# Causal mask of the exact scores: a bf16 matmul into PSUM, or a select on POOL

**Trace summary.** One profiled execution on the slowest core, in us unless ns is written; L12 is line 12 of the kernel. 1 busy time (PEld: TensorE's weight loads), 2 busy tenths in 40 slices (PEclk: granted clock), 3 DMA queues, 4 the chain that ended last, 5 costly groups with the idle time before them and its releaser, 6 DMA issues.

```text
span 2537.9 us, 50244 instructions
## 1 busy us (share of the span) xinstructions
PE 2385.4 (94%) x12980; PEld 1696.7 (67%) x13092; DVE 1484.9 (59%) x3418; ACT 1040.4 (41%) x2131; POOL 1695.4 (67%) x1619
## 2 busy tenths in 40 slices
PE   7889998999899999999987999989998999999998
PEld 6667665766566666666866666657665766666667
DVE  5576645665466646664555665456645666466544
ACT  4334443443434444443433444434343444434433
POOL 5547785677667776776434577847785777667763
PEclk9999998999899999999999999989998999999989
DMA  4000000000000000000100000000000000000001
GB/s 129 0 1 2 1 1 2 1 1 2 2 1 2 1 1 1 1 1 1 50 18 1 1 1 2 1 2 1 1 1 2 2 1 1 1 1 1 1 1 33
DMA packets 11670, 17.86 MB, mean 7 GB/s; under 512 B 496, under 2 KB 10224, under 8 KB 11376
## 3 DMA queue, kind: packets, MB, share of 16 engines
q1 hardware_dynamic: 8448, 8.39, 1.0%
q0 software_dynamic: 1088, 3.67, 0.6%
q10 hardware_dynamic: 1840, 2.36, 0.3%
HBM read 10.22 MB, written 4.19 MB: 6 GB/s over the span
## 4 chain that ended last, share of the span: by engine, by line
PE 72%; issue 14%; POOL 7%; DVE 5%; DVEq 1%; ACT 0%; POOLq 0%; ACTq 0%
PE bank L990 18%; PE bank L975 17%; PE bank L973 11%; PE bank L963 9%; PE bank L938 6%; PE bank L1010 5%; POOL split L465 4%; PE bank L1002 2%; PE bank L949 2%; DVE attnT L797 2%; POOL work L508 1%; DVE recipT L788 1%; DVE recipT L792 1%; PE bank L876 0%; DVE bank L769 0%
## 5 line engine op out<-in xcount | busy, mean ns | idle before, releaser
L508 POOL TENSOR_TENSOR work<-work 128x512 f32<-128x512 f32 x960 | 1257.0, 1312 | 142.8 <-PE bank L1002 55.0
L622 ACT ACTIVATE work<-bank 128x512 f32<-128x512 f32 x1088 | 650.1, 599 | 854.2 <-PE bank L975 408.2
L975 PE MATMUL bank<-split 128*128 128x512 f32 x2176 | 684.4, 396 | 0.0
L766 DVE TENSOR_REDUCE chunk_max<-bank 128x1 f32<-128x512 f32 (+1 forms) x768 | 479.2, 641 | 257.7 <-PE bank L963 253.7
L990 PE MATMUL bank<-work,values 128*64 128x256 f32 x4352 | 529.2, 385 | 0.3 <-ACT work L622 0.3
L973 PE MATMUL bank<-diag,ones_r 128*128 128x512 f32 x1088 | 492.6, 453 | 37.0 <-ACT values L582 12.5
L963 PE MATMUL bank<-split 128*128 128x512 f32 (+2 forms) x1280 | 456.6, 402 | 4.8 <-DVE chunk_max L769 4.6
L975 PEld LDWEIGHTS bank<-split 128*128 128x128 f32 x2176 | 412.6, 190 | 70.2
L990 PEld LDWEIGHTS bank<-work,values 128*64 128x64 f32 x4352 | 287.9, 136 | 198.5 <-issue 54.1
L484 POOL TENSOR_TENSOR rotated<-rope_a,rope_b 128x320 f32<-128x320 f32 x128 | 111.5, 871 | 368.2 <-DVE rope_b L756 367.9
L769 DVE CUSTOM_DVE_ANT_0 bank<-bank,causal 128x384 f32<-128x384 f32 (+3 forms) x512 | 283.6, 563 | 119.3 <-PE bank L963 111.0
(11 more groups left out here) (77 smaller groups left out, 2163.7 us busy)
## 6 DMA issues: line engine op xcount, KB each, us to landing
res<-in_L_attn_hidden_states SPq DMA_DIRECT2D x8, 512.0 KB, 3.7
out<-res SPq DMA_DIRECT2D x8, 512.0 KB, 2.9
wqkv<-in_L_attn_Wq POOLq DMA_DIRECT2D x2, 512.0 KB, 8.8
wout<-in_L_attn_Wo POOLq DMA_DIRECT2D x4, 256.0 KB, 11.1
work<-in_L_ffn_w_gate ACTq DMA_DIRECT2D x1, 768.0 KB, 4.9
work<-in_L_ffn_w_up ACTq DMA_DIRECT2D x1, 768.0 KB, 7.9
work<-in_L_ffn_w_down ACTq DMA_DIRECT2D x1, 768.0 KB, 11.8
cos_t<-rope_cos POOLq DMA_DIRECT2D x1, 512.0 KB, 13.8
```

The lines of the kernel that those rows point to most:

```text
L508: nc.gpsimd.tensor_tensor(row_acc[:, u % 2, :], probsT[:, i % P_SLOTS, :], other, ALU.add).then_inc(added, 1)
L622: nc.scalar.activation(probsT[:, i % P_SLOTS, :], ring_bank[plan.bank(s)][:, :], ACT.Exp).then_inc(exp_done, 1)
L766: nc.vector.tensor_reduce(cell, src, AX_X, ALU.max).then_inc(ring_emptied["dve"], 1)
L975: last = nc.tensor.matmul(sb_, keys[:, part, j * P:(j + 1) * P], queries[:, :, u * P:(u + 1) * P], start=False, stop=(part == 1 and j < u))
```

**Timings so far.**

| | before |
|---|---|
| median time, us (3 runs: 2536.8 to 2537.96) | 2537.53 |
| profiled execution, its own time, us | 2539.77 |
| span of its profile, us | 2537.9 |
| PE busy, us (share) | 2385.4 (94%) |
| PE weight loads busy, us (share) | 1696.7 (67%) |
| POOL busy, us (share) | 1695.4 (67%) |
| DVE busy, us (share) | 1484.9 (59%) |
| ACT busy, us (share) | 1040.4 (41%) |
| mean granted TensorE clock | 0.972 |

**Task.**

```python
def block(x):
    x = x + 0.5 * ffn(layernorm(x))
    x = x + attn(layernorm(x))
    return x + 0.5 * ffn(layernorm(x))

def attn(x):
    q, k, v = rope(x @ Wq), rope(x @ Wk), x @ Wv
    scores = einsum('bkgqd,bkpd->bkgqp', q, k) * D ** -0.5
    scores = where(tril, scores, -1e30)
    probs = softmax(scores)
    return einsum('bkgqp,bkpd->bkgqd', probs, v) @ Wo
```

**Modification.** The mask matmul of the diagonal block is taken out, with its bf16 constants. Exact scores of masked places now go through the exponential as they are. POOL then writes zero over them in the slot, by an affine_select over 128 x 512 fp32 elements in place, once for each unit and pass (128 times in all). It stands in POOL's step ACC of the diagonal block, ahead of the addition, and POOL waits for its end. The new semaphore `cut` also holds back the PV of the diagonal block. For unit 0, where POOL had nothing to add, the select is POOL's only work.

```diff
--- before.py
+++ after.py
@@ -302,9 +302,7 @@
         neg_max = sb("neg_max", [P, DIAG_SLOTS, G], F32)
         ident_r = sb("ident_r", [P, P], F32R)
         ident = ident_r[:, :].bitcast(F32)
-        ident_b = sb("ident_b", [P, P], BF16)
         causal = sb("causal", [P, CHUNK], BF16)
-        causal_kq = sb("causal_kq", [P, G, P], BF16)
         ones = sb("ones", [P, DH], F32)
         ones_r = sb("ones_r", [P, P], F32R)
 
@@ -353,6 +351,7 @@
         stage_lo = sem("stage_lo")
         exp_done = sem("exp_done")
         added = sem("added")
+        cut = sem("cut")
         attn_raw_ready = sem("attn_raw_ready")
         recip_done = sem("recip_done")
         pv_done = sem("pv_done")
@@ -418,18 +417,13 @@
 
             nc.gpsimd.memset(ident, 0.0).then_inc(consts_made, 1)
             nc.gpsimd.memset(causal[:, :], 0.0).then_inc(consts_made, 1)
-            nc.gpsimd.memset(causal_kq[:, :, :], 0.0).then_inc(consts_made, 1)
             nc.gpsimd.memset(ones[:, :], 1.0).then_inc(consts_made, 1)
             nc.gpsimd.memset(minus_half[:, :], -0.5).then_inc(consts_made, 1)
-            pool.wait_ge(consts_made, 5)
+            pool.wait_ge(consts_made, 4)
             nc.gpsimd.affine_select(out=ident_r[:, :], in_=ident, compare_op=ALU.not_equal, fill=1.0, base=0,
                                     pattern=[[-1, P]], channel_multiplier=1).then_inc(idents_made, 1)
             nc.gpsimd.affine_select(out=causal[:, CHUNK - P:CHUNK], in_=causal[:, CHUNK - P:CHUNK], compare_op=ALU.is_ge, fill=MASKED, base=0,
                                     pattern=[[-1, P]], channel_multiplier=1).then_inc(idents_made, 1)
-            nc.gpsimd.affine_select(out=causal_kq[:, :, :], in_=causal_kq[:, :, :], compare_op=ALU.is_ge, fill=MASKED, base=0,
-                                    pattern=[[0, G], [1, P]], channel_multiplier=-1).then_inc(idents_made, 1)
-            pool.wait_ge(idents_made, 3)
-            nc.gpsimd.tensor_copy(ident_b[:, :], ident).then_inc(idents_made, 1)
             nc.gpsimd.tensor_copy(ones_r[:, :].rearrange("p (a n) -> p a n", a=2), ones[:, :].unsqueeze(1).broadcast_to([P, 2, DH])).then_inc(idents_made, 1)
 
 
@@ -451,7 +445,7 @@
             pool.wait_ge(wk_loaded, 16 * DC)
             wk_cols = wqkv[:, :].rearrange("p (a n) -> p a n", n=QKV)[:, :, G * DH:RC]
             nc.gpsimd.tensor_scalar(wk_cols, wk_cols, float(DH) ** -0.5, None, ALU.mult).then_inc(key_scaled, 1)
-            for loop_sem in (rstd_ready, h_lo_ready, stage_lo, rot_ready, added):
+            for loop_sem in (rstd_ready, h_lo_ready, stage_lo, rot_ready, added, cut):
                 pool.sem_inc(loop_sem, LEAD)
 
             def rsqrt(n):
@@ -469,7 +463,7 @@
                     if m == (3 if this is not None else 0) and following is not None:
                         rsqrt(following)
 
-            count = Counts(pool, {k: per_pass[k] for k in ("tile2", "tile3", "block", "acc", "ring")})
+            count = Counts(pool, {k: per_pass[k] for k in ("tile2", "tile3", "unit", "block", "acc", "ring")})
 
             def attention(plan, b, kv, early=None):
 
@@ -497,6 +491,13 @@
 
                         i = s[1]
                         u, j = plan.blocks[i]
+                        if j == u:
+                            pool.wait_ge(exp_done, count("block", i + 1))
+                            pool.sem_inc(pool_step)
+                            row = probsT[:, i % P_SLOTS, :].rearrange("p (h q) -> p h q", h=G)
+                            nc.gpsimd.affine_select(out=row, in_=row, compare_op=ALU.is_ge, fill=0.0, base=0,
+                                                    pattern=[[0, G], [1, P]], channel_multiplier=-1).then_inc(cut, 1)
+                            pool.wait_ge(cut, count("unit", u + 1))
                         if j == 0:
                             continue
                         pool.wait_ge(exp_done, count("block", i + 1))
@@ -836,7 +837,7 @@
                 pe.sem_inc(loop_sem, LEAD)
 
 
-            pe.wait_ge(idents_made, 5)
+            pe.wait_ge(idents_made, 3)
             for i in range(9):
                 w, q = divmod(i, 3)
                 if q == 0:
@@ -973,9 +974,7 @@
                         nc.tensor.matmul(sb_, ones_r[:, :], diag[:, u % DIAG_SLOTS, :, :], start=True, stop=False)
                         for part in range(2):
                             last = nc.tensor.matmul(sb_, keys[:, part, j * P:(j + 1) * P], queries[:, :, u * P:(u + 1) * P],
-                                                    start=False, stop=(part == 1 and j < u))
-                        if j == u:
-                            last = nc.tensor.matmul(sb_, ident_b[:, :], causal_kq[:, :, :], start=False, stop=True)
+                                                    start=False, stop=(part == 1))
                         last.then_inc(ring_ready, 1)
                     elif s[0] == "PV":
 
@@ -986,6 +985,8 @@
                         if j == 0:
                             pe.wait_ge(attn_raw_ready, count("unit", u - 1))
                         pe.wait_ge(exp_done, count("block", i + 1))
+                        if j == u:
+                            pe.wait_ge(cut, count("unit", u + 1))
                         for half in range(2):
                             last = nc.tensor.matmul(attn_bank[u % 2][half * DH:(half + 1) * DH, 0:PAIRS * P],
                                                     values[:, j, :], probsT[:, i % P_SLOTS, half * PAIRS * P:(half + 1) * PAIRS * P],
```

**Estimate beforehand.** The prediction took PE to bound the kernel, except at the end of each pass, where POOL finishes last. It summed 2537.5 - 29 + 10 = 2518.5 us and said 2519 us, range 2506 to 2540.

**Outcome.** Change in run time: +0.32%.

| | before | after |
|---|---|---|
| median time, us (7 runs each, 2536.8 to 2541.24 and 2543.01 to 2549.87) | 2538.15 | 2547.46 |
| ratio after to before, 95% interval | | 1.0032 [1.0021, 1.0044] |
| profiled execution, its own time, us | 2539.77 | 2544.83 |
| span of its profile, us | 2537.9 | 2542.9 |
| PE busy, us | 2385.4 | 2367.7 |

The kernel became slower by 0.32%. PE has less to do, and the time is longer all the same. In the code after, the SUM is L1003, PV L991, POOL's addition L509 and its select L498. Y, at L1011 (L1010 before), is the multiplication of a unit's result with the output weights; it needs attnT, the result that DVE has divided by the SUM.

What follows compares the result with a forecast made beforehand.

Steps and rivals of the forecast that it cites:

- 128 mask matmuls, 0.23 us each, 29 us off PE: On PE: removing 128 mask matmuls, each 0.23 us in the chain of waits, was to save 29 us of work.
- Busy 94%: Over the whole span: PE is busy for 94%, so it bounds the kernel and hardly waits within a pass.
- PV follows a group later, so its wait for the select is hidden: Within a pass: most selects run in POOL's idle time, POOL being 67% busy, so PV's wait was expected to be hidden.
- The end of a pass gives back 1.3 us, 10 us in all: Each pass end: 0.8 us for unit 15's select, about 0.5 us for closed gap, longer PE idle and half clock; 8 times.
- One select was put at 0.8 us: On POOL: nearest row 0.64 us for 512 bf16 elements, about 0.8 us with waits, 100 us of POOL time in all.
- The way named for the other side: Pass ends: POOL 2.4 us behind, late rope work, PE at half clock; 36 us against 29, about 2545 us; slower 0.13.

**Why the prediction was wrong.**

It said 2519 us, 0.75% faster; the kernel took 2547.46 us against 2538.15, 0.32% slower (ratio 1.0032 [1.0021, 1.0044]). The select that replaces the matmul costs as much as the matmul's removal gives, 18 us each, and the constants that went with the matmul had held back POOL's loads at the start: without them the feed-forward weights land later, and that is what makes the kernel slower. Put back unused into the changed kernel, they brought it to 2539.35 us against 2539.4 (ratio 1.0000 [0.9991, 1.0010]).

In what follows a pass is one of the eight runs through attention and has units 0 to 15. For each unit PE multiplies the exponentials with the values (PV), sums them over the keys (SUM, after POOL has added up the blocks), and multiplies with the output weights (Y), once DVE has divided by that sum and written attnT.

**"128 mask matmuls, 0.23 us each, 29 us off PE": the price was right, the worth was not.** With the mask matmul alone left out the kernel took 2521.31 us against 2539.4: 18 us. PE works through its list in order, and in the middle of a pass the removed matmul often stood between a SUM and the Y that needs that SUM's reciprocal from DVE. PE's timelines, in the kernel before and then in the changed one, at such a place (start us, us; L975 and L976 are exact scores, L963 and L964 approximate ones, L1010 and L1011 are Y):

```profile
804.17 0.62 PE L975 MATMUL bank<-split 128*128 128x512 f32 x2
804.67 0.58 PE L963 MATMUL bank<-split 128*128 128x512 f32 x1
805.83 1.13 PE L1010 MATMUL bank<-wout,attnT 128*128 x4 [0.57 <-DVE attnT L797]
```

```profile
808.12 0.63 PE L976 MATMUL bank<-split 128*128 128x512 f32 x2
808.58 0.39 PE L964 MATMUL bank<-split 128*128 128x512 f32 x1
809.80 1.13 PE L1011 MATMUL bank<-wout,attnT 128*128 x4 [0.83 <-DVE attnT L798]
```

In the first the mask matmul is one of those in this stretch (its own record is missing, as those of 112 of the 128 are, but its weights were loaded at 804.63 us), and PE then waited 0.57 us for attnT; in the second it is gone, and the wait is 0.83 us: nothing won. From L975 to Y it is 1.66 us in the first and 1.68 us in the second. With the matmul alone left out, the waits of Y for attnT went from 32 times and 14.8 us to 48 times and 24.8 us, which takes 10 us of the 29, and the SUM waited 1.6 us longer for POOL (23.8 to 25.4). In every pass it was the Y of units 6, 7, 9 and 10 (counted from 0) whose wait appeared or grew, by 0.25 to 0.30 us each, about the price of the removed matmul. The chain of waits put the mask matmul on the path at 0.23 us; it does not tell that a wait stands ready just behind it. Busy 94% was an average too.

**"PV follows a group later, so its wait for the select is hidden": wrong at the end of each pass.** It held for units 0 to 13, but POOL works in order as well, and at the end of a pass it is behind PE. In the second pass PE had done all but the last PV at 666.24 us, while POOL was busy with additions of about 1.3 us each until 669.6 us; the select of unit 15 stands behind them. PE waited for selects 14 times, 31.6 us, up to 4.0 us at a time. Most of that took the place of the SUM's wait (23.8 us before, 2.0 after), but the last PV and six transposes now come after the wait instead of during it, and unit 14 lost 0.83 us where it had not waited before. With the select's time kept on POOL but PV free of it, the kernel took 2532.15 us, 7.2 us less than the 2539.35 of the changed kernel with the old constants.

**"The end of a pass gives back 1.3 us, 10 us in all": too small, and not the only place.** POOL's time alone costs 10.8 us (2532.15 us with the select on POOL and no wait of PV, 2521.31 with neither mask matmul nor select), near that term in size; with PV's wait it is 18.0 us (2539.35 - 2521.31), 2.3 us a pass. The profiled executions of the kernels that took 2539.35 and 2521.31 us are 15.9 us apart, and there the cost lies as follows: 13.3 us between the SUMs of units 13 and 15, 1.7 us a pass; 3.2 us between those of units 0 and 1, 0.40 us in every pass, for which the prediction has no term; and 2.4 us between those of units 1 and 13, about 1.6 of it in one pass, by a drop of the clock. The stretches between passes give 3.2 us back. One select was put at 0.8 us and takes 0.69 us and a standstill of 0.24 us. In the second pass the changed kernel, against the kernel before, gains 0.77 us between the SUMs of units 4 and 12 and gives back 1.68 us between those of units 12 and 15.

**The start was not in the sum at all.** The diff drops a memset, a select and a copy from POOL's start; the prediction has no term for them. But POOL issues its weight loads behind them. Its first load went out at 2.58 us instead of 3.92 us, and they shared the DMA engines for longer with the feed-forward weights, which ScalarE's queue loads. What moved between 2 and 14 us, before and then after (queue 10 is ScalarE's, with the feed-forward weights, queue 0 POOL's, each with packets, MB and share of 16 engines):

```profile
q10 hardware_dynamic: 1828, 2.35, 61.6%
q0 software_dynamic: 298, 0.96, 25.0%
```

```profile
q10 hardware_dynamic: 1706, 2.02, 55.5%
q0 software_dynamic: 368, 1.25, 32.4%
```

In the same 12 us POOL's queue moved 0.29 MB more and the feed-forward weights 0.33 MB less; w_up landed 11.4 us after its issue instead of 7.9, w_down 17.7 instead of 11.8. The Trainium skill, page "DMA: Bandwidth & Descriptors", section "Queues, rings and completion order", says that each DMA engine takes turns between the queues that have work for it, a packet at a time; the trace agrees in so far as what one queue gained the other lost, and does not show the turns one by one. PE transposes all three feed-forward weights, w_down last, ahead of its first feed-forward matmul, so that matmul came 6.65 us later (29.50 instead of 22.85 us), and 5.38 us of that were left at the first SUM. With only these constants moved behind the loads, and the mask matmul in place, the kernel took 2544.52 us against 2540.02 (ratio 1.0017 [1.0008, 1.0026]).

**The sum, from runs:** removal -18.1, POOL's time for the select +10.8, PV's wait for it +7.2: -0.1 us, and ratio 1.0000 was measured for these three. They are steps from one kernel to the next, so they add up by construction, and their sizes hold for this order: added while the mask matmul still stood, the select and PV's wait cost 25.0 us (2564.38 against 2539.4, ratio 1.0095 [1.0078, 1.0112]), and removing the matmul then gives 25.0 (2564.38 - 2539.35). Either way leads to the same kernel, at ratio 1.0000.

The start adds 4.5 us where it was changed alone, and 8.1 us as the difference of the changed kernel's median (2547.46) from that with the old constants (2539.35). These two come from separate comparisons, and the interval of the first (ratio 1.0017 [1.0008, 1.0026]) overlaps that of the whole change (1.0032 [1.0021, 1.0044]). In the profiled executions of the last two kernels the distance is 5.80 us at the first SUM and 5.94 at the last: the start is all but 0.1 us of it. The rest of the 8.1 us is within what the runs spread, and that goes with the clock. Of the seven runs of the changed kernel the three at a mean granted clock of 0.969 took 2548.98 to 2549.87 us, the other four, at 0.971 or 0.972, took 2543.01 to 2547.46. Why some runs had the lower clock is open.

In the trace of the changed kernel the granted clock falls to 0.5 from 2226.6 to 2230.0 us, early in the last pass, and 1.7 us are lost. The kernel with the old constants has the same drop in that pass, so it is no part of the difference between these two. The kernel with both matmul and select has one in its fourth pass (971.8 to 975.2 us). None of the four traces in which PV does not wait for a select has one inside a pass. With one trace of each kernel that speaks for the wait of PV as the cause, and does not show it.

**The way named for the other side** was that POOL, behind by three selects and more, would delay the rope work of the next head and make PE idle longer, at half clock. The slower outcome came, and the 2545 us named for it are close to the measured 2547.46, but that is chance: PE's longest wait at the end of a pass stayed near 4 us (3.99 us against 3.52), the stretch from unit 15's SUM to that of the next unit 0 was shorter after the second pass (23.05 us against 24.76), and the mean clock was 0.971 against 0.972.

**What to carry to other kernels.**

Before a removed instruction is counted at its full price, look at what the engine waits for next: if a wait for another engine stands a few instructions behind it, the wait takes the gain. Work moved to an engine that is idle on average is paid for where that engine is last, and a consumer that must now wait for it also pushes back whatever it used to do during the old wait. Small instructions ahead of an engine's first DMA set how soon its loads take part of the DMA engines from others; when they are dropped, put the loads that the start does not need behind those that it does, on purpose.

**What the runs showed of the hardware.**

POOL's affine_select takes 0.64 us for 128 x 512 elements at the median in fp32 (0.69 us in the mean), as it did in bf16 (0.638 us), half of an addition of two fp32 tiles of that shape (1.30 us).

Starting 1.34 us earlier with loads that the feed-forward stage does not need delayed two loads of 768 KB on another queue by 3.5 and 5.9 us; the delay was larger than the lead that caused it. With a lead of 1.40 us and nothing else changed it was 3.3 and 4.9 us.
